# Node-row transfers of 125 partitions issued as 112 and 13 partitions

### What does this kernel compute?

```python
x = x + L0_gnn(layernorm(x), ...)      # three relational graph layers, 3 relations
x = x + L0_ffn(layernorm(x), ...)      # 8 experts, each node to its best one
x = x + L1_gnn(layernorm(x), ...)      # one graph layer with degree norms
x = x + L1_ffn(layernorm(x), ...)      # attention of 12 heads, then 8 experts, each node to its best two

# rgcn_conv: xw = h @ w_rel[r];  agg = segment_mean(xw[edge_type, src], dst);  agg + h @ w_root + bias
# expert block: acc = acc + gate[:, e] * (act(x @ w1[e]) @ w2[e]) over the experts chosen
```

### Which lines change?

Each direct transfer between main memory and a tile of 125 partitions that holds nodes or edges is issued as two, of partitions 0 to 111 and of 112 to 124, on the same queue. The counts that semaphores are waited for are doubled to match. Bytes, destinations and the order of the work are as before. Broadcast loads of biases and indirect transfers are left as they are.

```diff
@@ -40,6 +40,7 @@
 UNIT = 3
+ROW_PARTS = ((0, 112), (112, TP))
@@ -320,7 +321,9 @@
             for t, n in ((e_src, "src"), (e_dst, "dst"), (e_typ, "typ")):
-                sp.dma_start(t[:EP, :], a[n].rearrange("(p j) -> p j", p=EP)).then_inc(sem("edges_in"), 16)
+                v = a[n].rearrange("(p j) -> p j", p=EP)
+                for lo, hi in ROW_PARTS:
+                    sp.dma_start(t[lo:hi, :], v[lo:hi, :]).then_inc(sem("edges_in"), 16)
@@ -344,9 +347,10 @@
                             sp.wait_ge(sem("pack_low"), NT * nth(tag) - NT + m + 1)
-                            sp.dma_start(rows_dram[m * TP:(m + 1) * TP, :],
-                                         packed_rows[:TP, m % 3, :, :].rearrange("p a d -> p (a d)")
-                                         ).then_inc(sem(f"{tag}_rows_out{m % 3}"), 16)
+                            for lo, hi in ROW_PARTS:
+                                sp.dma_start(rows_dram[m * TP + lo:m * TP + hi, :],
+                                             packed_rows[lo:hi, m % 3, :, :].rearrange("p a d -> p (a d)")
+                                             ).then_inc(sem(f"{tag}_rows_out{m % 3}"), 16)
                         sp.wait_ge(sem(region), value)
@@ -356,8 +360,9 @@
                                 sp.wait_ge(sem("last_sum"), m - 1)
-                            sp.dma_start(again[:TP, m % 2, :], x3_dram[m * TP:(m + 1) * TP, :]
-                                         ).then_inc(sem(f"last_in{m % 2}"), 16)
+                            for lo, hi in ROW_PARTS:
+                                sp.dma_start(again[lo:hi, m % 2, :], x3_dram[m * TP + lo:m * TP + hi, :]
+                                             ).then_inc(sem(f"last_in{m % 2}"), 16)
@@ -447,7 +452,7 @@
                 for i, n in enumerate((4, 3, 3)):
-                    pool.wait_ge(sem(f"{tag}_rows_out{i}"), 16 * n)
+                    pool.wait_ge(sem(f"{tag}_rows_out{i}"), 32 * n)
                 pool.nop().then_inc(sem(f"{tag}_out_free"), 2)
@@ -493,7 +498,9 @@
             act.dma_start(router32[:, :, :], a["router"].rearrange("(k p) n -> p k n", p=128)).then_inc(sem("consts_in"), 16)
-            act.dma_start(acc[:TP, :, 0:D], a["x"].rearrange("(t p) d -> p t d", p=TP)).then_inc(sem("x_in"), 16)
+            x_rows = a["x"].rearrange("(t p) d -> p t d", p=TP)
+            for lo, hi in ROW_PARTS:
+                act.dma_start(acc[lo:hi, :, 0:D], x_rows[lo:hi, :, :]).then_inc(sem("x_in"), 16)
             for t in range(3):
@@ -508,7 +515,7 @@
                         if m >= 3:
-                            act.wait_ge(sem(f"{pack}_rows_out{m % 3}"), 16 * (m // 3))
+                            act.wait_ge(sem(f"{pack}_rows_out{m % 3}"), 32 * (m // 3))
                         act.activation(packed_rows[:TP, m % 3, 0, :], stage[:TP, m % 2, :], ACT.Copy
@@ -544,12 +551,14 @@
                             for q, t in enumerate((early_hi[r], early_lo[r])):
-                                act.dma_start(early_dram[r, q], t[:TP, :, :].rearrange("p m n -> p (m n)")
-                                              ).then_inc(sem("early_out"), 16)
+                                for lo, hi in ROW_PARTS:
+                                    act.dma_start(early_dram[r, q, lo:hi, :], t[lo:hi, :, :].rearrange("p m n -> p (m n)")
+                                                  ).then_inc(sem("early_out"), 16)
                     else:
                         for q, t in enumerate((y_hi, y_lo)):
-                            act.dma_start(t[:TP, :, :].rearrange("p m n -> p (m n)"), early_dram[r, q]
-                                          ).then_inc(sem("early_back"), 16)
+                            for lo, hi in ROW_PARTS:
+                                act.dma_start(t[lo:hi, :, :].rearrange("p m n -> p (m n)"), early_dram[r, q, lo:hi, :]
+                                              ).then_inc(sem("early_back"), 16)
@@ -564,7 +573,7 @@
             act.dma_start(sorted_p[:, :], edge_dram.rearrange("(p t) o -> p (t o)", p=128)).then_inc(sem("sorted_in"), 16)
-            act.wait_ge(sem("early_out"), 16 * 2 * NREL)
+            act.wait_ge(sem("early_out"), 32 * 2 * NREL)
             act.nop().then_inc(sem("adj_free"), 2)
@@ -582,9 +591,9 @@
             for h in range(2):
-                act.dma_start(second_back[:TP, 5 * h:5 * h + 5, :],
-                              a["x"][5 * h * TP:(5 * h + 5) * TP, :].rearrange("(t p) d -> p t d", p=TP)
-                              ).then_inc(sem(f"res_in{h}"), 16)
+                for lo, hi in ROW_PARTS:
+                    act.dma_start(second_back[lo:hi, 5 * h:5 * h + 5, :], x_rows[lo:hi, 5 * h:5 * h + 5, :]
+                                  ).then_inc(sem(f"res_in{h}"), 16)
@@ -647,9 +656,10 @@
                     for c, back in enumerate((first_back, second_back)[:PICKS[tag]]):
-                        act.dma_start(back[:TP, 5 * h:5 * h + 5, :],
-                                      moe_dram[tag][c * N + 5 * h * TP:c * N + (5 * h + 5) * TP, :]
-                                      .rearrange("(t p) d -> p t d", p=TP)).then_inc(sem(f"{tag}_back{h}"), 16)
+                        back_rows = moe_dram[tag][c * N:(c + 1) * N, :].rearrange("(t p) d -> p t d", p=TP)
+                        for lo, hi in ROW_PARTS:
+                            act.dma_start(back[lo:hi, 5 * h:5 * h + 5, :], back_rows[lo:hi, 5 * h:5 * h + 5, :]
+                                          ).then_inc(sem(f"{tag}_back{h}"), 16)
@@ -672,7 +682,9 @@
             act.wait_ge(sem("gz_free"), 2 + 2 * NT)
-            act.dma_start(x3_dram.rearrange("(t p) d -> p t d", p=TP), acc[:TP, :, 0:D]).then_inc(sem("x3_out"), 16)
+            x3_rows = x3_dram.rearrange("(t p) d -> p t d", p=TP)
+            for lo, hi in ROW_PARTS:
+                act.dma_start(x3_rows[lo:hi, :, :], acc[lo:hi, :, 0:D]).then_inc(sem("x3_out"), 16)
             act.dma_start(bias_b[:TP, 0:D], row_bias("v_b")).then_inc(sem("bias_in"), 16)
@@ -746,11 +758,13 @@
             experts("m1")
+            out_rows = out.rearrange("(t p) d -> p t d", p=TP)
             for h in range(2):
                 act.wait_ge(sem("m1_added"), h + 1)
-                act.dma_start(out[5 * h * TP:(5 * h + 5) * TP, :].rearrange("(t p) d -> p t d", p=TP),
-                              acc[:TP, 5 * h:5 * h + 5, 0:D]).then_inc(sem("stored"), 16)
-            act.wait_ge(sem("stored"), 32)
+                for lo, hi in ROW_PARTS:
+                    act.dma_start(out_rows[lo:hi, 5 * h:5 * h + 5, :], acc[lo:hi, 5 * h:5 * h + 5, 0:D]
+                                  ).then_inc(sem("stored"), 16)
+            act.wait_ge(sem("stored"), 64)
@@ -786,7 +800,7 @@
                 dve.tensor_scalar(below[:, 1 + c, :], iota_n[:, :EJ], pidx[:, c:c + 1], None, ALU.is_gt)
-            dve.wait_ge(sem("edges_in"), 48)
+            dve.wait_ge(sem("edges_in"), 96)
             then(dve.tensor_scalar(src_tile[:EP, :], e_src[:EP, :], float(TP), None, ALU.is_ge))
@@ -889,7 +903,7 @@
-            dve.wait_ge(sem("x_in"), 64)
+            dve.wait_ge(sem("x_in"), 80)
             dve.wait_ge(sem("consts_in"), 64)
@@ -994,7 +1008,7 @@
             for m in range(NT):
-                dve.wait_ge(sem(f"res_in{m // 5}"), 16)
+                dve.wait_ge(sem(f"res_in{m // 5}"), 32)
                 dve.scalar_tensor_tensor(acc[:TP, m, 0:D], acc[:TP, m, 0:D], 0.0, second_back[:TP, m, :], ALU.max, ALU.add
@@ -1136,7 +1150,7 @@
                 for h in range(2):
-                    dve.wait_ge(sem(f"{tag}_back{h}"), 16 * PICKS[tag])
+                    dve.wait_ge(sem(f"{tag}_back{h}"), 32 * PICKS[tag])
                     for c, back in enumerate((first_back, second_back)[:PICKS[tag]]):
@@ -1184,7 +1198,7 @@
             normalize_stats("n3")
-            dve.wait_ge(sem("x3_out"), 16)
+            dve.wait_ge(sem("x3_out"), 32)
             for m in range(NT):
@@ -1311,7 +1325,7 @@
             for m in range(NT):
-                dve.wait_ge(sem(f"last_in{m % 2}"), 16 * (m // 2 + 1))
+                dve.wait_ge(sem(f"last_in{m % 2}"), 32 * (m // 2 + 1))
                 dve.tensor_tensor(acc[:TP, m, 0:D], acc[:TP, m, 0:D], again[:TP, m % 2, :], ALU.add
@@ -1403,7 +1417,7 @@
                     if stored:
-                        pe.wait_ge(sem("early_back"), 32 * (r + 1))
+                        pe.wait_ge(sem("early_back"), 64 * (r + 1))
                     else:
```

### What does the profiler show before the change?

The page is one execution under the profiler, slowest core; times in us unless marked ns, Lnnn a source line. Parts: engine busy times, 40 slices in busy tenths (PEclk is TensorE's granted clock), DMA queues, the critical chain, the costliest instruction groups (busy, mean ns, idle before and its releaser), DMA issues. The chain is left out here.

```text
span 4209.4 us, 67024 instructions
## 1 busy us (share of the span) xinstructions
PE 3083.7 (73%) x22117; PEld 2312.3 (55%) x22118; DVE 1730.0 (41%) x3346; ACT 821.8 (20%) x1587; POOL 830.6 (20%) x567
## 2 busy tenths in 40 slices
PE   4397009986999999999996572837878887763882
PEld 2265005554777888878885461735545655552671
DVE  8321018851112111121115654255667567675442
ACT  0111001100001000010000241101534654342450
POOL 2777770000000111110102521000000000002220
PEclk9998559998999999999998595968788988775995
DMA  3012010001000000000001362010000000003543
GB/s 92 6 33 79 1 18 15 0 22 43 13 13 17 26 27 24 12 26 23 23 12 40 115 204 89 12 55 15 4 12 12 1 12 12 12 23 108 173 141 123
DMA packets 86240, 177.47 MB, mean 42 GB/s; under 512 B 16744, under 2 KB 58198, under 8 KB 84628
## 3 DMA queue, kind: packets, MB, share of 16 engines
q1 hardware_dynamic: 52802, 94.84, 7.1%
q0 software_dynamic: 18400, 36.02, 3.4%
q10 hardware_dynamic: 14926, 45.12, 2.8%
HBM read 135.66 MB, written 39.90 MB: 42 GB/s over the span
## 5 line engine op out<-in xcount | busy, mean ns | idle before, releaser
L1415 PE MATMUL ps<-y_hi,adj 125*125 125x384 f16 (+1 forms) x1800 | 605.8, 337 | 75.9 <-DMA y_lo<-early_products 49.8
L1353 PE MATMUL ps<-whi,hT_hi 128*125 128x384 f16 (+1 forms) x1840 | 618.6, 336 | 35.9 <-DVEq L1167 13.9
L1354 PE MATMUL ps<-wlo,hT_hi 128*125 128x384 f16 (+1 forms) x1840 | 618.0, 336 | 0.0
L1355 PE MATMUL ps<-whi,hT_lo 128*125 128x384 f16 (+1 forms) x1840 | 617.6, 336 | 0.0
L1416 PE MATMUL ps<-y_lo,adj 125*125 125x384 f16 (+1 forms) x1800 | 604.8, 337 | 0.0
L397 POOL CAST whi<-wraw 128x2304 f16<-128x2304 f32 (+4 forms) x37 | 73.5, 1986 | 2013.2 <-PE ps L1355 1911.1
L413 POOL DMA_INDIRECT edge_slots<-packed,addr x320 | 387.5, 1211 | 168.3 <-issue 117.7
L950 DVE SCALAR_TENSOR_TENSOR acc<-ps,inv_cnt,acc 125x384 f32 (+1 forms) x180 | 115.1, 640 | 579.5 <-PE ps L1416 579.5
L1415 PEld LDWEIGHTS ps<-y_hi,adj 125*125 x1800 | 247.1, 137 | 145.6 <-issue 82.0
L1353 PEld LDWEIGHTS ps<-whi,hT_hi 128*125 x1840 | 252.6, 137 | 102.3 <-issue 38.6
L542 ACT ACTIVATE y_hi<-ps 125x384 f32 (+1 forms) x150 | 75.3, 502 | 1159.0 <-PE ps L1355 1159.0
(11 more groups left out here) (273 smaller groups left out, 5834.4 us busy)
## 6 DMA issues: line engine op xcount, KB each, us to landing
wraw<-in_rel SPq DMA_DIRECT2D x6, 1568.0 KB, 7.5
wraw<-in_wi SPq DMA_DIRECT2D x8, 1152.0 KB, 5.6
w_raw<-in_wo SPq DMA_DIRECT2D x8, 1152.0 KB, 8.5
wraw<-in_w SPq DMA_DIRECT2D x8, 1152.0 KB, 5.8
w_raw<-in_w SPq DMA_DIRECT2D x8, 1152.0 KB, 8.1
wraw<-in_rel SPq DMA_DIRECT2D x6, 1344.0 KB, 6.1
token_rows<-packed_rows SPq DMA_DIRECT2D x20, 375.0 KB
first_back<-moe_m ACTq DMA_DIRECT2D x4, 1875.0 KB
```

The lines of the kernel that those rows point to most:

```text
L1353: pe.matmul(p, xh, wh, start=first, stop=False)
L1354: pe.matmul(p, xh, wl, start=False, stop=False)
L1355: return pe.matmul(p, xl, wh, start=False, stop=last)
L1415: pe.matmul(ps[:TP, 2 + u, 0:Oc], x, y_hi[:TP, s, 0:Oc], start=(s == 0), stop=False)
```

### How fast was the old version?

| | |
|---|---|
| time, median of 3 runs | 4214.81 us (4214.13 to 4215.45) |
| span of the profiled execution | 4209.4 us |
| PE, DVE, ACT, POOL busy | 73%, 41%, 20%, 20% |
| mean granted clock of TensorE | 0.858 |
| DMA moved | 177.47 MB, mean 42 GB/s |
| queue q10 (ACT's) | 45.12 MB, 2.8% of 16 engines' span |
| queue q1 (SyncE's) | 94.84 MB, 7.1% |

### Faster or slower?

Change in run time: -2.6%.

The changed kernel takes 4102.70 us (median of 4 runs, 4100.55 to 4105.41) beside 4214.47 us for the kernel before on the same chip: a ratio of 0.974, 95% interval 0.9726 to 0.9754, or 111.8 us less. The profiled execution has a span of 4098.7 us against 4209.4 us, with 177.47 MB moved in both.

What follows compares the result with a forecast made beforehand. TensorE was 73% busy, but serial hand-overs waiting for bulk node-row transfers were where the change acts; terms of 129 us, with about 5 from smaller transfers less issue costs, gave 4214.8 - 132 = 4083 us, range 4055 to 4110.

Steps and rivals of the forecast that it cites:

- The cause: Node-row transfers: 125 partitions use five of sixteen DMA engines, 25 partitions each; with 112 and 13 the fullest has 8.
- The rival of the prediction: Node-row transfers: 13-partition piece on one engine, 20 partitions against 25; a fifth of waiting goes, about 4190 us; slower: 0.02.
- The places: Serial hand-overs where every engine waits for one bulk transfer of node rows: early-product reads, x3 store, first expert block, end.
- reads of the early products: Three reads of the early products: 49.8 us of TensorE waiting, of which two thirds go, 33 us.
- the first expert block's results: Return of the first expert block: of 46.5 us of waiting about 27 go.
- the store of x3: Store of x3: of 21.4 us about 18 go, since ten of its thirty are hidden behind DVE.
- the end of the kernel: Kernel end: last pair of adds starts at about 4141.5 instead of 4179.8, 38 us; last store saves 13 us.
- everything small: Smaller transfers (packed rows, the last residual, the edge list): may add about 5 us of gain.
- the read terms: Bulk node-row reads: a 1875 KB transfer, 15.1 us at 127 GB/s, takes about 5 us and its latency, 7 in all.
- The last store: End of the kernel: 21.2 us from 4188.2 to the end of the span become about 8.5, 13 us gained.
- The cost of the doubled issues: Added issues of the split transfers: a few tenths of a microsecond each, taking back some of the gain.

### Why was the prediction right in direction and too high in gain?

The forecast was 4083 us (4055 to 4110), 132 us less than before; 4102.7 us were measured, 112 us less.

**The cause was right and is shown.** It said that a transfer of 125 partitions keeps five of the sixteen DMA engines busy, and that 112 and 13 keep nearly all of them busy. While the last expert block's results are read back (four reads of 1875 KB), the share of time in which the DMA engines are busy went from 0.32 to 1.04 of sixteen. With pieces of 100 and 25 partitions, which divide over ten and five engines, it was 0.65 and the kernel took 4160.1 us, about half of the gain. With pieces of 115 and 10, which divide over five and ten engines, the kernel took 4217.2 us beside 4212.7 before: as many pieces, no gain. So the kernel became 112 us faster because its serial transfers of node rows run on sixteen engines instead of five; having two pieces in flight brings nothing by itself. The rival of the prediction (the 13 partitions on one engine, about 4190 us) did not come: where the small pieces were read alone, the share was 0.85, about thirteen engines of sixteen (0.81).

**The places were right.** Side by side in both timelines, the forecast and the measured gains are: reads of the early products (relation products made ahead and stored) 33 and 22 us, the first expert block's results 27 and 20, the store of x3, the running sum kept for later, 18 and 15, the end of the kernel 51 (38 and 13) and 38, and everything small 5 and 15 (6 before the early reads, 9 between the x3 store and the last result of the second expert block: where that block starts, DVE's wait for the copy of x3 fell from 24.9 to 12.1 us and TensorE's for gathered rows from 55.0 to 47.0).

**The size of the read terms was wrong, and the step that failed is known.** The forecast scaled a 1875 KB transfer with the partitions on the fullest engine, 8 for 25, "about 5 us and its latency, 7 in all", as if each engine kept its 25 GB/s. For stores that was nearer than for reads. The last store ends 8.7 us after the last add where 8.5 were forecast, at 343 GB/s in its large piece and 280 over its whole length, and the x3 store fell 3 us short. The reads run at 236 GB/s, 15 GB/s to an engine, so four of them took 37.4 us instead of the 25 or so that would have left the adds waiting for nothing but one another. The shape of the pieces does that, not a limit of the main memory. When the same reads were issued as one piece of 128 partitions, they ran at 400 GB/s, with the same share of 1.0, and the kernel took 4084.2 us. From the first issue of those reads to the end of the span it was then 51.6 us faster than the kernel before, beside the 51 that were forecast. As 112 and 16 they fell back to 249 GB/s and 4099.7 us. With the 112 pieces issued ahead of the 13 pieces, the first ran at 267 to 289 GB/s and the second at 87. So the rate is lost in both; by these rates the last four reads lose some 7 us in each.

That the kernel with 128 partitions lands within 2 us of the forecast 4083 is in part luck: its reads of the early products are those of the changed kernel, where 22 us came instead of 33, and the small transfers gave 15 instead of 5.

What in the layout costs the rate was not seen in the records. The large pieces of reads ran at 267 to 289 GB/s and that of the last store at 343. Several engines that write to the same part of the on-chip memory at once would explain it; this is argued, not shown. The cut also changes which rows of main memory an engine reads, and no run tells that apart; nor was a store of 128 partitions run. The Trainium skill, page "SBUF — State Buffer", section "Door 1: The DMA port swizzle", says that a transfer's rate depends on how many of sixteen ports its partitions reach. By that section's table partitions 0 to 111 reach all sixteen ports and 112 to 124 only four, which fits the 87 GB/s of the small pieces but not the 280 of the large ones beside 400. The Trainium skill, page "DMA: Bandwidth & Descriptors", section "The descriptor swizzle", says that in a 128-partition transfer each engine writes a port of its own. The 400 GB/s fit that, and whether the engines meet at ports with seven partitions each, no run here shows.

The Trainium skill, page "SBUF — State Buffer", section "Can I just issue two DMAs to hit both halves?", says of two transfers at once, one to each half of the partitions, that they only serialize. The case agrees where a cut leaves the bulk on as many engines: 115 and 10 brought nothing, and 112 and 16 instead of 128 even took the reads from 400 to 249 GB/s. It is no advice against cutting 125, where the cut brought more engines and took 112 us away.

**The cost of the doubled issues** was forecast as a small give-back. The kernel with 115 and 10 has all those issues and no spread, and its one run is 4.5 us above the median before, 1 us below the slowest of that kernel's own runs. As far as one run tells, the issues cost no more than a few microseconds.

### What carries over to other kernels?

Read the DMA share while only one bulk transfer runs. Well under 1.0 (0.32 here, with 125 partitions) is a sign that it runs on few of the sixteen engines, and then its partition count is the first thing to look at; only waits that end with such a transfer are worth anything. Then look at GB/s as well, since a share of 1.0 is no proof of full rate: 112 and 13 partitions gave 236 GB/s on reads and 128 in one piece gave 400. Where a few partitions of padding can be read along, 128 in one piece is the better cure for loads. For stores only 112 and 13 was measured, at 280 GB/s in all and 343 in the large piece.

### What did the runs show of the hardware?

- A DMA engine's rate in reads depends on how the partitions are dealt out: 25.4 GB/s with five engines of 25 partitions, 17 to 18 with pieces of 100 and 25, 15 with 112 and 13, 25 with 128. The DMA share was 1.0 both at 236 GB/s and at 400, so busy time of a DMA engine does not mean that it moves data at its full rate.
- Cut into 112 and 13, the last store ran at 343 GB/s in its large piece and the last reads, with their large pieces issued first, at 267 to 289 in those. Large and small together it was 280 for the store and 236 for the reads.
- Pieces of 13 partitions by 15 KB, four in a row, are read at only 87 GB/s, at a share of 0.85.
